# Tile rows in memory at a pitch of 8448 bytes instead of 8256

**Profiler page.** How to read it: one execution, slowest core, us unless ns; L and a number is a source line. 1 busy time by engine, 2 the same in 40 slices (tenths; PEclk the granted TensorE clock), 3 DMA queues, 4 the chain that set the end, 5 groups by cost and what they waited for, 6 DMA issues and landing times. The chain is left out here.

```text
span 1013.9 us, 38319 instructions; the slowest of 8 cores (1002.8 to 1013.9 us)
## 1 busy us (share of the span) xinstructions
PE 755.8 (75%) x17188; PEld 642.3 (63%) x17188; DVE 753.8 (74%) x455; ACT 85.6 (8%) x216; POOL 499.9 (49%) x917
## 2 busy tenths in 40 slices
PE   8898676666776767776777777666776778999990
PEld 6888576666676666666666666666776767544440
DVE  2599787878887878877888888777888874576760
ACT  3430000000000000000000000000000011100000
POOL 2188877864655465545654655465546662000000
PEclk9998999999999999999999999999999999999995
DMA  9999999999999999999999999999999999299999
GB/s 274 328 334 322 330 334 331 333 333 333 335 331 336 332 335 331 333 331 336 335 335 332 336 330 334 333 333 325 326 324 328 329 347 323 116 278 320 376 351 337
DMA packets 42755, 329.43 MB, mean 325 GB/s; under 512 B 4866, under 2 KB 5250, under 8 KB 6114
## 3 DMA queue, kind: packets, MB, share of 16 engines
q1 hardware_dynamic: 39024, 295.00, 85.3%
q10 hardware_dynamic: 3698, 34.07, 9.8%
HBM read 295.35 MB, written 33.70 MB: 325 GB/s over the span
## 5 line engine op out<-in xcount | busy, mean ns | idle before, releaser
L1029 PE MATMUL ps<-early 128*64 128x65 f32 x16384 | 581.8, 229 | 224.5 <-PEq L1022 171.9
L840 DVE TENSOR_REDUCE ring_own<-early 128x64 f32<-128x2048 f32 x256 | 582.2, 2286 | 178.9 <-PEq L1023 174.4
L1029 PEld LDWEIGHTS ps<-early 128*64 128x64 f32 x16384 | 547.4, 142 | 259.3 <-issue 259.1
L671 POOL TENSOR_TENSOR col_sum<-col_sum,ring_own 64x64 f32<-64x64 f32 (+7 forms) x544 | 167.4, 308 | 286.8 <-DVE ring_own L840 256.0
L613 POOL TENSOR_TENSOR ring_own<-early,const 32x1024 f32<-32x1024 f32 x64 | 185.5, 2916 | 25.0 <-PEq L1023 11.5
L746 ACT ACTIVATE stage<-ps 128x260 f32<-128x260 f32 x128 | 49.7, 388 | 719.4 <-PE ps L1029 708.1
L849 DVE TENSOR_REDUCE far_sum<-ring_own 32x64 f32<-32x2048 f32 x32 | 72.9, 2277 | 3.9 <-POOL ring_own L613 3.2
L600 POOL TENSOR_TENSOR shared<-shared,stage 128x512 f32<-128x512 f32 x62 | 72.5, 1190 | 0.0
L1226 PE MATMUL ps<-ring_own,mixer 128*128 128x512 f32 x96 | 41.6, 593 | 0.4 <-DVE ring_own L981 0.4
L981 DVE SCALAR_TENSOR_TENSOR ring_own<-ps,row_sum,stage 128x1024 f32<-128x1024 f32 x24 | 29.7, 1280 | 12.7 <-PE ps L1226 12.7
L1226 PE MATMUL ps<-early,mixer 128*128 128x512 f32 x80 | 35.0, 594 | 0.0
(11 more groups left out here) (176 smaller groups left out, 177.4 us busy)
## 6 DMA issues: line engine op xcount, KB each, us to landing
early<-band SPq DMA_DIRECT2D x256, 1032.0 KB, 22.1
strips_out<-ring_own ACTq DMA_DIRECT2D x7, 2048.0 KB, 27.4
ring_own<-strips_in SPq DMA_DIRECT2D x6, 2048.0 KB, 16.9
early<-strips_in SPq DMA_DIRECT2D x5, 2048.0 KB, 27.3
strips_out<-ring_own ACTq DMA_DIRECT2D x8, 1024.0 KB, 17.7
strips_out<-early ACTq DMA_DIRECT2D x4, 2048.0 KB, 29.7
strips_out<-early ACTq DMA_DIRECT2D x4, 512.0 KB, 2.9
const<-const_f SPq DMA_DIRECT2D x1, 838.5 KB, 8.2
```

The lines of the kernel that those rows point to most:

```text
L671: last = nc.gpsimd.tensor_tensor(to, to, part_sum[lo:hi, t % sums, h:end], ALU.add)
L840: nc.vector.tensor_reduce(part_sum[:, t % sums].rearrange("p h c -> p c h"), rows_of(s, e), AX.XYZ, ALU.add).then_inc(summed, 1)
L1029: last = mm(regions[lane:lane + WIDE, m // BANK_REGIONS, m % BANK_REGIONS], chunk(i // 2, i % 2, k, False), chunk(i // 2, i % 2, k, True), ...
```

**Timings so far.**

- median of 3 runs: 1012.24 us (1011.6 to 1012.58)
- the profiled execution's own time: 1015.74 us
- its span on the slowest core: 1013.9 us (the cores: 1002.8 to 1013.9)
- TensorE, VectorE, GpSimd, ScalarE busy: 755.8, 753.8, 499.9, 85.6 us
- read from memory, written: 295.35 MB, 33.70 MB
- mean rate over the span: 325 GB/s

**Reference program.**

```python
def _gn(v, G=8, eps=1e-5):
    g = v.reshape(B_, G, C_ // G, H_, W_)
    m, s = jnp.mean(g, axis=(2, 3, 4), keepdims=True), jnp.var(g, axis=(2, 3, 4), keepdims=True)
    return ((g - m) / jnp.sqrt(s + eps)).reshape(v.shape)

# _conv_ref: for i, blocks in enumerate(PARTITIONS):      (15 partitions of {i0, i1, o0, o1})
#     Y += _basis_apply(X, weights[i], blocks, eye_n, ones_n)
# return Y + jnp.sum(bias)
x = x + _L0_conv_ref(_gn(x), L0_conv_weights, L0_conv_bias)
x = x + _L1_conv_ref(_gn(x), L1_conv_weights, L1_conv_bias)
x = x + _L2_conv_ref(_gn(x), L2_conv_weights, L2_conv_bias)
x = x + _L3_conv_ref(_gn(x), L3_conv_weights, L3_conv_bias)
```

**Patch.** The host writes each row of a tile at a pitch of 2112 words (8448 bytes, 33 times 256) and leaves the last 48 words zero. The kernel still loads the 2064 words of each row, from a tensor that is now 2112 wide. Before, the row pitch was the 8256 bytes of the row itself, 32 times 256 and 64 more, so rows began at 0, 64, 128 and 192 bytes past a multiple of 256 in turn.

```diff
+PITCH = 64 * 33
...
     v[:, :, :, 0:DATA], v[:, :, :, EIGHT - DATA:] = data[:, :, :, 0], data[:, :, :, 1]
-    return v.reshape(-1, BLK, TILE)
+    rows = np.zeros((PARTS * tiles_per_range, BLK, PITCH), np.float32)
+    rows[:, :, 0:TILE] = v.reshape(-1, BLK, TILE)
+    return rows
...
                 sp.dma_start(early[:, s * TILE:(s + 1) * TILE],
-                             bands[t // tiles_per_band][t % tiles_per_band]).then_inc(v_in[s], 16)
+                             bands[t // tiles_per_band][t % tiles_per_band, :, 0:TILE]).then_inc(v_in[s], 16)
```

**Forecast.** The prediction took the reads of the 256 tiles, 812 us in all, to bound the stage. Taking 9.5 us for alignment off 1012.2 gave 1002.7, so 1003 us, with 993 to 1014 in eight cases of ten.

**After the run.** The kernel needs nearly the same time, 0.45% less.

The kernel after takes 1006.47 us (median; 1004.83 to 1013.86), the kernel before 1011.6 us beside it. The ratio is 0.9955, interval 0.994 to 0.997: faster by 0.45%, about 5 us.

A forecast was written before the change was run, and what follows sets the result against it.

The forecast's parts named there:

- What bounds the kernel: Tile stage: reads of the 256 tiles bound it, 3.18 us a tile; tensor engine busy 2.3 us, VectorE about 2.6 us.
- the queue never runs dry: Tile loads: the median issue lands 22.1 us later, seven tiles, so loads are always waiting.
- Where the gain comes from: Tile reads: aligned row starts raise the read rate, saving an estimated 9.5 us, nearly whole at the kernel's end.
- aligned strip rows: Strip units' rows of 16384 bytes, beginning at multiples of 256, read at 341 GB/s with the DMA engines full.
- the prediction's estimate by it: Tile reads: unaligned starts also fetch 96 bytes a row in the mean, 1.2% of 8256, worth 9.4 us.
- the rival that the prediction named: Tile reads: memory's own rate sets 333 GB/s whatever the alignment; time stays at 1012 us; within 0.2% had chance 0.27.
- The prediction's sum: Whole kernel: 1012.2 us less 9.5 us saved on tile reads gives 1002.7, so 1003 us.
- The way to end slower: Tile reads: memory pays for the 2.3% longer stretch with holes, 19 us more, kernel 1031 us; slower had chance 0.13.
- The comparison behind the number: Strips at 341 GB/s against tiles at 333: all alignment would save 19 us; half was taken, 9.5 us.

**Why the prediction was right in time and direction, and wrong in its reason.**

**What bounds the kernel: right.** The prediction said that the 256 tile loads bound the first 800 us and that only their rate can change. The reductions took 2286 ns each before and after, TensorE and VectorE waited for tiles in both, and the first load behind the tiles came 7.3 us earlier with spans 6.8 us shorter. Its remark that the queue never runs dry holds only for the slowest part of each load: a tile's last part landed 22 us after its issue, but its first of sixteen after 10.8 us in the mean and 5.0 at the least.

**Where the gain comes from: wrong.** This is the step that failed. The prediction took the 2.4% by which aligned strip rows come faster than the unaligned tile rows (341 against 333 GB/s), gave half to alignment, and got 9.5 us. The main cause of the measured 5.1 us is the pitch of 8448 bytes, and not that it makes rows begin at multiples of 256. A pitch of 8512, with rows at 0, 64, 128 and 192 bytes past a multiple of 256 in turn as in the kernel before, took 1006.35 us. A pitch of 8448 with every row 64 or every row 192 bytes off took 1006.43 and 1006.69 us. The change itself took 1006.47, the kernel before 1011.6 to 1012.0 beside them. Alignment is worth nothing that these runs could see; they would not show a single microsecond. That the forecast time still came within 4 us was luck: it took half of a difference that was not one of alignment.

The Trainium skill, DMA: Bandwidth & Descriptors, "How a descriptor splits into AXI transactions", says that an unaligned start makes the engine fetch the bytes below it; the prediction's estimate by it was 9.4 us. If the bytes are fetched, the runs show no time for them: 64 against 192 bytes off differ by 0.26 us, in kernels of which single runs spread by about 4 us or more.

**What in the pitch: partly settled.** In the kernel before the DMA engines were idle for 3% of the tile stage. They were idle for none that shows at pitches 8448, 8512 and 16640, for 0.5% at 8704, for 1% at 8288, again for 3% at 16512 (two tiles interleaved row by row, not contiguous and without holes; no gain), and for 6.5% at exactly 16384, which took 1.8% longer than the kernel before. From 16384 to 16640 nothing changes but 256 bytes of pitch, and the time falls from 1029.92 to 1009.06 us. A row's start, the contiguity of a load's source or the presence of a hole can't make these 21 us; where successive rows fall in memory is what is left.

For the change's own 5 us one rival stands. Rows that follow each other without a gap at 8256 took the time of before, also with the tiles themselves moved apart (ratio 1.0), and every kernel at a pitch of 8288 to 8704, whose source is not contiguous, gained. Against contiguity as the whole cause speak the interleaved tiles (not contiguous, ratio 1.0004) and the pitch of 8288, which gained 0.3% by the runs with every granted clock above 0.96 (1016.15 against 1019.05 us) where 8448 gained 0.5%. But the interleaved tiles were also spread over 2.1 MB, which may cost something of its own, and no run tried that apart.

The Trainium skill, DMA: Bandwidth & Descriptors, in the table of "Latency and other measured facts", reports copies that lose rate at row pitches of large powers of two (103 GB/s at 4 MiB), a cure by 4 KiB of padding (214 GB/s) where 192 bytes did nothing, and infers streams that meet in the same channels. The runs here agree in kind, at 16384 bytes, with 256 bytes enough for most of it; the channels themselves show in no trace here. Closeness to a multiple of 8192 bytes orders most of the runs (64 bytes over: no gain, 96: 0.3%, 256 and 320: 0.5% or more, 512: 0.4%, 0: a loss), but not all: 128 over gave nothing at the double pitch, and 16640 gained less than 8448.

**The size: half of the forecast.** Forecast 9.5 us, measured 5.1. The 3% of idle time that closed would have been worth 24 us of the 812 if the transfers had kept their length. They got 2.3% longer (354.6 to 362.8 ns a packet), and the rate rose by 0.4%, from 332.5 to 333.9 GB/s; four kernels with a gain on that kind of chip (pitches 8448, 8512, 8448 with the rows off by 64 or 192) stand between 333.8 and 334.0. So the rival that the prediction named, a rate near 333 GB/s set on the memory's side, fits most of what was seen: nearly all of the idle time was taken back by longer transfers. That memory is the limit is read from this ceiling; no run took the memory away.

The higher rate is only half of what the profiles gained. By the 249th tile, as many rows had landed 3.4 us earlier than before, but the tile was complete 6.9 us earlier (805.0 instead of 811.9 us), since its last part trailed by 5.9 us instead of 9.4. The same shows at pitch 8704: rows land as fast as at 8448, but the last part trails by 8.7 us, and the kernel is about 2 us slower. The prediction's sum had only the rate. How far apart the parts of a tile land (6.9 and 6.2 us from first to last at 8448 and 8512, 11.0 at 8256, 14.2 at 16384) goes with the idle time in these kernels. That it makes the idle time isn't shown, and it doesn't go with the gain everywhere: with the tiles moved apart and rows at 8256 it was 8.2 us, and nothing was gained.

**The way to end slower: not borne out.** The prediction said that memory might pay for the bytes skipped, 2.3% of the stage and 19 us. Skipping 448 bytes a row (pitch 8704) took 1008.28 us, which is faster than before, and skipping 8384 (pitch 16640) took 1009.06. A kernel did end slower, at 16384, by the pitch and not by the bytes skipped.

**The comparison behind the number.** The strips' 341 GB/s was read from 10 us on one core. In the kernel before, the same core shows 360 GB/s from 820 to 830 us, while the last tiles were still landing from unaligned rows at 8256; that alone speaks against alignment. In the kernel after, the strips come at 342 GB/s from 833 to 843 us, which is the same work 7 us earlier, and at 324 GB/s from 840 to 850 us. Ten microseconds, in which other cores are already in another stage, could not carry the sum.

**What to carry to other kernels.**

When loads bound a kernel, compare the DMA engines' busy share with the rate: a few per cent of idle time under a full queue can come from how the rows lie in memory, and a pitch near a large power of two should be tried with 256 bytes more. Then expect only a part of that idle time back: here the transfers lengthened by 2.3% as 3% of idle time closed. Look at when the last part of a load lands too, and not only at the rate, since that is what the engines wait for. An "aligned" layout changes pitch, holes and contiguity with it, so each has to be varied alone before the gain is credited to alignment.

**What the runs showed of the hardware that was not expected.**

- 256 bytes of row pitch, with alignment and holes alike, moved the kernel by 21 us (1029.92 to 1009.06 us) and the DMA engines' busy share in the tile stage from 0.935 to 1.00, means of eight cores.
- A hole of only 32 bytes after rows of 8256 gave 0.3% (1016.15 against 1019.05 us), one of 192 bytes 0.5% (1006.11 against 1011.6).
- The sixteen parts of one load land 11.0 us apart from first to last in the kernel before and 6.9 in the kernel after, at the same 22 us from issue to the last; half of the gain in the profiles came from that.
- The share of busy DMA engines is no measure of what they move. It went from 0.97 to 1.00 with 0.4% more bytes per second, the rest being longer transfers.
- At the pitch of 16384 the cores spread apart, with spans from 1012.0 to 1029.4 us, where the change has 997.0 to 1004.3.
